# The reflected columns copied by ScalarE instead of GpSimd, and a branch hint on three chunk loops, in a blur and adder-convolution kernel

## What was changed

The function `reflect` moves from GpSimd's program to ScalarE's, where it stands ahead of `x_sum` of the same group: in the first stage behind four of the six x1 evictions, in the chunk loops at step 71 of a half chunk. The chunk loops of ScalarE, VectorE and TensorE are built with `hint_back_edge=True`; the loops of SyncE and GpSimd are as before.

```diff
         @block.gpsimd
         def _(pool):
-            def reflect(g, p):
-                wait_counted(pool, x_loaded, 16 * g + 16)
-                for dst, src in ((0, 4), (1, 3), (W + 2, W), (W + 3, W - 1)):
-                    nc.gpsimd.tensor_copy(xin[:, p, :, dst:dst + 1], xin[:, p, :, src:src + 1]).then_inc(reflected, 1)
...
             def first_coefs(g, p, at):
-                reflect(g, p)
                 wait_counted(pool, x_seen, g + 1)
...
+            def reflect(g, p):
+                act.wait_ge(x_loaded, 16 * g + 16)
+                for dst, src in ((0, 4), (1, 3), (W + 2, W), (W + 3, W - 1)):
+                    nc.scalar.copy(xin[:, p, :, dst:dst + 1], xin[:, p, :, src:src + 1]).then_inc(reflected, 1)
...
+            reflect(0, 0)
             x_sum(0, 0)
             x_square(0, 0)
             for g in range(AHEAD):
...
                 for n in range(4):
                     x1_tiles(g, g % 2, n)
+                reflect(g + 1, (g + 1) % 2)
                 x_sum(g + 1, (g + 1) % 2)
...
                 if step == X_SUM_STEP:
+                    reflect(g + 1, 1 - p)
                     x_sum(g + 1, 1 - p)
...
-                with act.Fori(start, end) as k:
+                with nc.Fori(start, end, engines=(mybir.EngineType.Activation,), hint_back_edge=True) as k:
...
-                with dve.Fori(first, end) as k:
+                with nc.Fori(first, end, engines=(mybir.EngineType.DVE,), hint_back_edge=True) as k:
...
-                with pe.Fori(first, end) as k:
+                with nc.Fori(first, end, engines=(mybir.EngineType.PE,), hint_back_edge=True) as k:
```

## What the kernel has to compute

```python
def _gn(v, G=16, eps=1e-5):
    g = v.reshape(B_, G, C_ // G, H_, W_)
    m = jnp.mean(g, axis=(2, 3, 4), keepdims=True)
    s = jnp.var(g, axis=(2, 3, 4), keepdims=True)
    return ((g - m) / jnp.sqrt(s + eps)).reshape(v.shape)

# layer 0: 5x5 Gaussian blur, separable, with two reflected rows and columns at each edge
xp = jnp.pad(xn, ((0, 0), (0, 0), (pad, pad), (pad, pad)), mode='reflect')
out = conv(conv(xp, kh), kv)
x = x + out                      # applied to _gn(x)

# layer 1: adder convolution, 3x3, 32 -> 32 channels, inputs and weights quantised to 8 bits
def per_out(wk):
    return -jnp.sum(jnp.abs(pr - wk[None, :, None]), axis=1)
x = x + _L1_conv_ref(_gn(x), weight)
```

## The kernel as it stood

| | before |
|---|---|
| median of 3 runs | 34082.57 us (34041.45 to 34112.83) |
| the profiled execution, time / span | 34058.4 us / 34056.6 us |
| VectorE (DVE) busy | 33094.0 us, 97% |
| ScalarE (ACT) busy | 32528.9 us, 96% |
| TensorE (PE) busy | 27532.6 us, 81% |
| GpSimd (POOL) busy | 9621.6 us, 28% |
| reflected copies on GpSimd, 516 | 7112.6 us, mean 13831 ns |

### Its profile

How to read it: one execution, slowest core, us unless ns; L and a number is a source line. 1 busy time by engine, 2 the same in 40 slices (tenths; PEclk the granted TensorE clock), 3 DMA queues, 4 the chain that set the end, 5 groups by cost and what they waited for, 6 DMA issues and landing times.

```text
span 34056.6 us, 746125 instructions
## 1 busy us (share of the span) xinstructions
PE 27532.6 (81%) x320300; PEld 9864.3 (29%) x320300; DVE 33094.0 (97%) x15360; ACT 32528.9 (96%) x7474; POOL 9621.6 (28%) x1677
## 2 busy tenths in 40 slices
PE   7888888888888888888888888888888888766666
PEld 2232222322222322223222223222222232222222
DVE  4999999999999999999999999999999999999999
ACT  4999999999999999999999999999999999999999
POOL 1221124343311242433433432214332344200000
PEclk7999999999999999999999999999999999999999
DMA  3211111111111111111111111111111111111110
GB/s 114 55 43 40 45 46 40 42 44 44 43 40 49 43 40 45 46 40 43 42 46 43 40 46 45 40 43 46 42 43 42 46 43 40 42 24 21 24 24 17
DMA packets 707013, 1449.32 MB, mean 43 GB/s; under 512 B 152852, under 2 KB 284436, under 8 KB 695376
## 3 DMA queue, kind: packets, MB, share of 16 engines
q1 hardware_dynamic: 703568, 1398.62, 16.2%
HBM read 694.31 MB, written 672.14 MB: 40 GB/s over the span
## 4 chain that ended last, share of the span: by engine, by line
DVE 42%; issue 38%; PE 12%; ACT 6%; POOL 1%; DVEq 0%; ACTq 0%; POOLq 0%; SPq 0%; DMA 0%; PEld 0%
DVE feat_d L787 41%; PE sums L916 7%; ACT feat_a L607 5%; PE blurred L843 2%; PE blurred L847 1%; POOL spread L477 1%; ACT q_int L538 1%; PE sums L927 1%; PE blurred L870 0%; POOL coef L477 0%; PE blurred L862 0%; PE blurred L866 0%; ACT q_int L533 0%; POOL xin L464 0%; DVE q_int L706 0%
## 5 line engine op out<-in xcount | busy, mean ns | idle before, releaser
L787 DVE TENSOR_SCALAR feat_d<-xt,qw 128x8224 bf16 x14291 | 32543.4, 2357 | 425.4 <-PE sums L916 421.5
L607 ACT ACTIVATE feat_a<-xt,neg_qw 128x8224 bf16 (+1 forms) x4141 | 29361.2, 7155 | 691.4 <-PE sums L916 682.3
L916 PE MATMUL sums<-feat_d,sel 128*32 128x512 bf16 x228656 | 15550.4, 400 | 4436.1 <-DVE feat_d L787 4312.9
L916 PEld LDWEIGHTS sums<-feat_d,sel 128*32 128x32 bf16 x228656 | 5419.4, 100 | 15278.4 <-DVE feat_d L787 9131.5
L464 POOL COPY xin<-xin 128x8 f32<-128x8 f32 x516 | 7112.6, 13831 | 3252.9 <-DMA xin<-x 3252.9
L916 PE MATMUL sums<-feat_a,sel 128*32 128x512 bf16 x66256 | 4791.0, 413 | 1480.6 <-ACT feat_a L607 1477.6
L477 POOL TENSOR_TENSOR spread<-x_stats,moment 128x1 f32<-128x1 f32 x257 | 532.5, 2072 | 15074.9 <-DVE moment L689 10052.9
L843 PE MATMUL blurred<-xin,kept 128*128 128x512 f32 x7040 | 4000.5, 650 | 0.0
L916 PEld LDWEIGHTS sums<-feat_a,sel 128*32 128x32 bf16 x66256 | 1668.8, 102 | 4462.2 <-ACT feat_a L607 2105.5
L843 PEld LDWEIGHTS blurred<-xin,kept 128*128 128x128 f32 x7040 | 1073.8, 190 | 1543.9 <-issue 1523.6
L477 POOL TENSOR_TENSOR coef<-moment,neg_half 128x1 f32<-128x1 f32 x257 | 901.4, 3508 | 1456.4 <-DVE moment L695 773.4
(11 more groups left out here) (78 smaller groups left out, 4629.7 us busy)
## 6 DMA issues: line engine op xcount, KB each, us to landing
xin<-x SPq DMA_DIRECT2D x130, 2048.0 KB, 9.5
x_scratch<-xin SPq DMA_DIRECT2D x128, 2048.0 KB, 7.6
res<-x_scratch SPq DMA_DIRECT2D x4096, 64.0 KB, 2.1
out<-res SPq DMA_DIRECT2D x4096, 64.0 KB, 1.9
xt<-q_scratch SPq DMA_DIRECT2D x256, 578.2 KB, 9.5
q_scratch<-q_int SPq DMA_DIRECT2D x256, 514.0 KB, 9.2
halo<-xin SPq DMA_DIRECT2D x2390, 12.0 KB
feat_a<-xin SPq DMA_DIRECT2D x180, 12.0 KB
```

What stands on the lines that cost most here:

```text
L607: nc.scalar.activation(feat_a[:, slot, :], xt[:, bass.ds(source + (tap // 3) * QP, FEAT)], ACT.Relu, bias=neg_qw[:, (u * FU + f) * TAPS + ...
L787: nc.vector.tensor_scalar(feat_d[:, slot, :], xt[:, bass.ds(source + (tap // 3) * QP, FEAT)], qw[:, (u * FU + f) * TAPS + tap:(u * FU + f) ...
L916: ins = nc.tensor.matmul(sums[32 * j:32 * j + 32, u % 2, r * W:(r + 1) * W], sel[:, s * (FU + 1) + f, :], feat[:, slot, at:at + W], start= ...
```

## Forecast, written ahead of the run

The prediction took VectorE, busy 97% of the span, to bound the kernel. Its terms, -130 us for the hint, +30 for the first stage's copies and +30 for the chunk loops' copies, gave about 34010 us, range 33910 to 34130 us.

## Measured

New time over old: 0.9952, so close to no change.

| | before | after |
|---|---|---|
| median | 34082.57 us (5 runs, 34041.45 to 34112.83) | 33929.1 us (5 runs, 33848.76 to 33935.7) |
| ratio, 95% interval | | 0.9952 [0.9938, 0.9965] |
| the profiled execution, time / span | 34058.4 / 34056.6 us | 33935.7 / 33933.9 us |
| GpSimd busy | 9621.6 us, 28% | 3022.7 us, 9% |
| ScalarE busy | 32528.9 us | 32578.7 us |

The change makes the kernel 0.48% faster, 153 us by the medians. The time of the prediction was 34010 us with a range down to 33910 us; the measured time lies in it, and the gain is twice the one forecast.

The account below looks back on a forecast made before the run.

Parts of the forecast that it names:

- GpSimd is not a limit.: Whole kernel: VectorE, busy 97% of the span, bounds it; its features take as long with GpSimd's copies as without.
- A stall of VectorE of 2.34 us: Chunk loops, right behind the copies' new place: VectorE already stands 2.34 us because ScalarE's features come late.
- The first stage was to pay 30 us: First 18 groups: copies delay ScalarE's sum of x, costing 1.5 to 2 us in each of 17 groups, 30 us.
- ScalarE's half microsecond a group in the chunk loops was to cost 30 us: 110 groups of the chunk loops: 0.5 us more on ScalarE, paid by about every second group, 30 us.
- The slack of about 3%: Chunk loops: ScalarE has about 3% of slack, busy 1928.24 of 2000 us.
- The hint was to save 130 us at the loop returns: Late chunk starts: TensorE's instruction fetch behind the taken branch mostly goes, about 2 us over 63 returns, some 130 us.
- a cost of 60: Moved copies on ScalarE: 30 us in the first stage and 30 us in the chunk loops.

## Review

### Why the prediction was right in its range and wrong in its steps

The main cause of the gain is that GpSimd no longer makes copies that hang behind VectorE: VectorE's idle time at the steps where TensorE waits for GpSimd's arithmetic behind such a copy fell from 186.2 to 70.7 us. With the copies moved to ScalarE and no hint the kernel took 34000.5 us, 0.9974 of the time before [0.9963, 0.9984]. With the hints and no moved copies it took 34078.7 us, 0.9994 [0.9985, 1.0004]. Both together gave 0.9952 [0.9938, 0.9965]. About 100 us come from the move alone, and the hints are worth some 70 us (34000.5 to 33929.1 us) only once the copies are gone. These are sizes by the medians: the intervals of the move alone and of both together overlap slightly.

- "GpSimd is not a limit." This step failed. VectorE's features take as long with GpSimd's copies as without, that part held (2357 and 2355 ns). But the harm goes the other way. In the kernel before 42 of 516 copies last about 150 us, hanging over some 66 features until VectorE's next instruction of another kind, and all of VectorE's idle time at steps 84 to 96 of the second half chunk lies in the 42 half chunks with such a copy. The page before hinted at it: a mean of 13831 ns for a copy whose shortest took 188 ns. The waiting was not for the copies but for `spread`, the instruction behind them in GpSimd's program. TensorE takes its work in fixed order, so it stood up to 7.2 us on it, and VectorE ran out of slots.
- A stall of VectorE of 2.34 us, at step 95 of a half chunk and so behind step 71, where the copies were to go, was put down to late ScalarE features. This was the misread row, and with it a cost was forecast where there was a gain. The idle time of VectorE at steps 84 to 96 of the second half chunk was 186.2 us before, and 64.3 us with the copies moved alone. TensorE's record 11 us ahead of that stall says what it stood on: 5.81 us on GpSimd's `spread`. VectorE's view names TensorE alone.
- The first stage was to pay 30 us. The preparation of a group takes 47.8 us before and after; by the last clip of the stage the kernel after is 1.9 us behind, by the first feature 5.0 us (3.1 us of it arise behind that clip), and the 5 us by which VectorE starts later in each group are slack. So this term was too large by some 25 us; it took a delay of ScalarE for a delay of the group.
- ScalarE's half microsecond a group in the chunk loops was to cost 30 us. Four copies take 0.51 us. With them left out the kernel took 33897.4 us (0.9943 of the time before, against 0.9952), about 30 us less, though the intervals overlap, and 53 us less in the profiled execution. A cost of this order fits, but neither 0 nor 90 us is excluded. The slack of about 3% was 3.6% by its own numbers (1928.24 us busy of 2000).
- The hint was to save 130 us at the loop returns. The place and the mechanism held: VectorE's idle time at the starts of the 55 chunks with preparation fell from 146.0 us to 0.0, and it takes TensorE's hint to do it (139.3 us stay with VectorE's and ScalarE's hints alone). The largest gap between TensorE's matmuls there fell from a median of 3.48 us to 0.16 us. (TensorE runs the 64 chunks in three loops, so it has 61 loop returns, not 63.) What failed is the step from idle time saved to time saved. With the copies on GpSimd the 146 us came back as 181.5 us at steps 84 to 119, because copies that had got through around the idle time at the chunk start now hung: copies over 100 us went from 42 to 88, and of the first halves of the 55 chunks from none to 48. With the copies gone it is 113.9 us at the chunk starts that the hints take to 0.0, and 64 us come back at the later coefficient steps: those two stretches have 225.8 us of idle time after the whole change and 161.8 us with the copies moved alone.

So the sum of -130 + 30 + 30 = -70 us has the measured -153 us within its range by luck, as errors partly offset each other: a gain of the hints put at 130 us that was 0 alone and some 70 beside the moved copies, and a gain of 100 us of the moved copies taken for a cost of 60.

That hanging instructions on GpSimd cost this time, and not the copying itself, was tested by adding work. With the hints, the copies still on GpSimd, and one VectorE addition of 128x1 elements in each half chunk at step 8, where VectorE runs nothing but features, the kernel took 33836.5 us, 0.9923 [0.9907, 0.994]: 240 us less than without that addition, and 93 us less than the whole change (the two intervals overlap slightly). Copies over 100 us fell from 88 to 15, and VectorE's idle time in the 55 chunks from 435.8 to 194.6 us.

On the clash of the two engines, the Trainium skill, page "SBUF — State Buffer", section "Who interferes with whom", says that GpSimd and VectorE, when VectorE works in a fast mode that takes two pairs of memory ports, contend for a shared port pair, that whoever issues first has it for the whole instruction and that the other fully blocks. The trace agrees that GpSimd blocks, and shows more: the loser is not always served when the instruction ends. Many copies take 2.3 us, one feature, but some wait out 66 features in a row. That it is the ports for which these copies wait, no run here shows.

On the loop return, the Trainium skill, page "Runtime: NRT & Kernel Launch", section "Instruction fetch mechanics", says that a taken branch to a page of instructions that is not at hand makes the engine wait for a fetch. The trace fits this: a gap of 3.48 us at TensorE's return without the hint, 0.16 us with it; that the gap is a fetch is concluded from it and not seen.

Open are two points. What decides whether a copy passes at the next feature or hangs isn't shown; 14 copies hung right behind the added instruction. The other is the idle time that the whole change leaves. Part of it looks like the same trouble with GpSimd's own arithmetic: 29 of its `spread` instructions take 11 us and seven of its `coef` instructions 61 us, where most take 2 to 4 us, and TensorE's wait for `spread` is 368.9 us in all, not less than the 340.6 us before. The 84.3 us at steps 84 to 119 of the first half and 84 to 96 of the second all lie in the 20 half chunks where a GpSimd instruction of over 10 us stands in that stretch or just ahead of it, and none in the other 90. Of the 225.8 us at the later coefficient steps, 141.1 us lie in 26 such half chunks and 84.7 us in the other 84. That these long instructions cause the idle time was not tried.

### What to carry to other kernels

When a helper engine shows instructions whose mean is many times the shortest, look for the instruction behind them in its program and for whoever waits for that one: a chain of helper, in-order engine and bottleneck makes a cheap instruction expensive. Idle time of a saturated engine can be what lets a starved engine through, so before counting a removed gap as gain, ask who got on in it. And follow a stall to its first link: the bottleneck's own view names only the engine next to it.

### What the runs showed of the hardware

A GpSimd copy of 0.2 us can hang for 150 us behind VectorE's bf16 `tensor_scalar` instructions when these follow each other with no idle time (130 of 130 long copies in two traces). It ends 0.05 to 0.07 us after the end of the last of them, when two small VectorE instructions that read PSUM (the engines' accumulation memory) follow. One addition with both inputs in SBUF (the engines' main on-chip memory) in that place frees it as well: 88 copies end 0.13 to 0.16 us after its start, about at its end. I had not expected that 110 such additions would pay 240 us.
